# Attention with a feed-forward gate: a new order of score tiles, six of them early, and other orders at both ends

## What was changed

1. Six instead of four score tiles of the next batch are computed at the end of an iteration, between the `pv` matmuls. `KEY_PARTS` follows, so the keys are normalised in parts of 6 and 7 tiles.
2. Tile 12 moves into the bank of tile 10, and tile 11 is alone in the last bank and is scored last. The last maximum therefore covers 128 partitions of 256 columns (before, 65 partitions). It needs one score after the pair's maximum.
3. `receptance_and_key` becomes `key_product` and `receptance`, with tile 10 between them. Queries come before `transpose_y` on TensorE, before `copy_y` on ScalarE.
4. The Newton steps, the transpose of the deviations and the line through HBM run for `b + 2` at the end of an iteration, not for `b + 1` in it.
5. The variances of the two output norms are scaled on VectorE (`variance`) instead of GpSimd.
6. Head: statistics before the gate's constants; the first keys in four parts, transposed between the first scores; 44 clock products become 20 and 10, with some in iteration 0. Tail: clock products (`keep_clock_up`), receptance in a bank of its own, and mix, square and final sum of the last batch's key branch on VectorE. A clock product is a matmul of the identity whose output nobody reads.

The core of the diff:

```diff
-EARLY = 4
+EARLY = 6
+SCORE_ORDER = tuple(range(10)) + (12, 10, 11)
+BANK_TILES = ((0, 1), (2, 3), (4, 5), (6, 7), (8, 9), (10, 12), (11,))
@@ sync, iteration
-                    do(write_line, nxt)
-                    do(read_rows, nxt)
-                do(load_keys, new)
-                do(load_raw, b.shift(RAW_AHEAD))
-                do(store, old)
+                        do(load_keys, new)
+                        do(load_raw, ahead)
+                        do(load_queries, ahead)
+                    do(write_line, new)
+                    do(store, old)
+                    do(read_rows, new)
@@ gpsimd, iteration
-                do(newton, nxt)
...
                 do(root, prev, 1)
-                do(final, old)
+                do(newton, new)
+                if not is_last(old):
+                    do(final, old)
@@ tensor, iteration
-                for i in range(EARLY, 6):
-                    do(scores, b, i)
-                do(transpose_y, old)
                 do(scores, b, 6)
                 do(queries, nxt)
-                for i in range(7, 10):
+                do(transpose_y, old)
+                for i in (7, 8, 9, 12):
                     do(scores, b, i)
-                do(receptance_and_key, old)
-                for i in range(10, KT):
-                    do(scores, b, i)
+                do(key_product, old)
+                do(scores, b, 10)
+                do(receptance, old)
+                do(scores, b, 11)
-                    for n in range(0, 4):
+                    for n in range(0, 3):
                         do(pv, prev, 1, n)
                     do(transpose_tops, b)
-                    for n in range(4, 10):
+                    if b.known and b.n == 0:
+                        keep_clock_up(n_ps, 5)
+                    for n in range(3, 8):
                         do(pv, prev, 1, n)
                     do(transpose_top_cols, b)
-                    for n in range(10, KT):
+                    for n in range(8, 11):
                         do(pv, prev, 1, n)
                 for n in range(BANKS):
                     do(shift_scores, b, n)
+                    for n in range(11, KT):
+                        do(pv, prev, 1, n)
-                do(transpose_queries, nxt)
+                    do(transpose_queries, nxt)
                     for n in range(0, 3):
                         do(pv, b, 0, n)
                     do(value, old)
@@ scalar, iteration
-                do(copy_y, old)
                 do(queries, nxt)
+                do(copy_y, old)
...
-                do(normalise_x1, prev)
-                do(begin_tops, nxt)
-                do(roots, new)
+                    do(roots, new)
+                    do(normalise_x1, prev)
+                    do(begin_tops, nxt)
@@ vector, maximum_of_last
-                r = rows(KT - 1)
-                nc.vector.tensor_tensor(joined[0:r, :], joined[0:r, :], scores_at(KT - 1)[0:r, :],
-                                        ALU.max).then_inc(tops_joined, 1)
+                nc.vector.tensor_tensor(joined[:, :], joined[:, :], scores_at(SCORE_ORDER[-1]), ALU.max).then_inc(tops_joined, 1)
@@ vector, iteration
+                if is_last(old):
+                    last_mix_of_key()
+                    last_key_squared()
-                do(maximum, b, 1)
-                do(maximum, b, 2)
-                    do(turn_rstd, nxt)
-                do(maximum, b, 3)
-                do(maximum, b, 4)
+                for bank in range(1, 5):
+                    do(maximum, b, bank)
                 do(statistics_x, new)
                 do(statistics, new, range(0, 2))
                 do(maximum, b, 5)
                 do(join_maxima, b)
                 do(maximum_of_last, b)
                 do(statistics, new, range(2, 3))
                 do(split_maximum, b)
                 do(statistics, new, range(3, 5))
+                    do(normalise_keys, nxt, 0)
                 do(read_values, prev, 1)
                 do(plus_b3, prev)
                 do(statistics_o, prev)
+                do(variance, prev, 0)
                 do(centre_o, prev)
-                    do(normalise_keys, nxt, 0)
                 do(add_residual, prev)
                 do(statistics_x1, prev)
+                do(variance, prev, 1)
+                do(statistics, new, range(5, PAIRS - 1))
+                do(shift_x1, prev)
                     do(normalise_keys, nxt, 1)
-                do(shift_x1, prev)
-                do(statistics, new, range(5, PAIRS - 1))
                 do(gated_value, old)
+                if not (b.known and b.n == -1):
+                    do(turn_rstd, new)
```

More of the change, by code:

```diff
@@ L178, in build, with is_last, receptance_at @@
         half_ps = s_ps[BANKS - 1][:, SQ:2 * SQ]
+        def is_last(c):
+            return c.known and c.n == B - 1
         def u_at(c, t):
-            return s_ps[0][:, 0:DV] if c.known and c.n == B - 1 and t == 1 else n_ps[:, 0:DV]
+            return s_ps[0][:, 0:DV] if is_last(c) and t == 1 else n_ps[:, 0:DV]
+        def receptance_at(c):
+            return s_ps[3][:, 0:SQ] if is_last(c) else n_ps[:, SQ:2 * SQ]
+        FIRST_PARTS = tuple((lo, min(lo + 4, KT)) for lo in range(0, KT, 4))
         consts_in = sem("consts_in")
@@ L254, in build, with bank_of @@
         COMBINED, K_RSTD = 6, 5
-        TOP_STEPS = BANKS - 1
+        TOP_STEPS = 6
         block = stack.enter_context(nc.Block())
+        def bank_of(i):
+            return next(bank for bank, tiles in enumerate(BANK_TILES) if i in tiles)
         def scores_at(i):
-            return s_ps[i // 2][:, (i % 2) * SQ:(i % 2 + 1) * SQ]
+            half = BANK_TILES[bank_of(i)].index(i)
+            return s_ps[bank_of(i)][:, half * SQ:(half + 1) * SQ]
         def exponentials_of(bank):
-            return 1 + max(PV_ORDER.index(i) for i in (2 * bank, 2 * bank + 1) if i < KT)
+            return 1 + max(PV_ORDER.index(i) for i in BANK_TILES[bank])
         def row_group(i):
@@ L280, in build @@
         MEAN, SQUARES = 1, 2
-        PV_ORDER = [i for bank in BANK_ORDER for i in (2 * bank, 2 * bank + 1) if i < KT]
+        PV_ORDER = [i for bank in BANK_ORDER for i in BANK_TILES[bank]]
         @block.sync
@@ L332, in iteration @@
             def iteration(b):
-                nxt, new, old = b.shift(1), b.shift(2), b.shift(-2)
+                old, new, ahead = b.shift(-2), b.shift(2), b.shift(RAW_AHEAD)
                 if b.known and b.n == -AHEAD:
+                    load_queries(new)
                     load_first_raw()
-                do(load_queries, new)
-                if nxt.known and nxt.n == 0:
+                    load_raw(ahead)
+                    load_queries(ahead)
                     no_line_for_first()
                 else:
-                    do(write_line, nxt)
-                    do(read_rows, nxt)
-                if not (new.known and new.n == 0):
-                    do(load_keys, new)
-                do(load_raw, b.shift(RAW_AHEAD))
-                do(store, old)
+                    if b.known and b.n == -1:
+                        load_raw(ahead)
+                        load_queries(ahead)
+                        load_keys(new)
+                    else:
+                        do(load_keys, new)
[4 more added lines that the diff above has]
+                    do(read_rows, new)
             run_pipeline(sp, iteration)
@@ L428, in mix @@
                 pool.wait_ge(y_evac, c.upto(2, which + 1))
-                if which == 0:
-                    if not c.first(1):
-                        pool.wait_ge(rk_done, c.upto(1, 0))
+                if (which == 0 or is_last(c)) and not c.first(1):
+                    pool.wait_ge(rk_done, c.upto(1, 0))
                 to, rest, part = ((mixed_k, rest_k, part_k), (mixed_r, rest_r, part_r))[which]
@@ L459, in root @@
             def root(c, which):
[L460 to L464, removed]
+                ve, r = ((ve4, r4), (ve5, r5))[which]
+                pool.wait_ge(eps_added, c.upto(2, which + 1))
                 if which == 0 and not c.first(1):
@@ L502, in scores @@
                     pe.wait_ge(q_done, c.upto(1, 1))
[L503 to L507, removed]
+                if c.first(1):
+                    pe.wait_ge(first_keys, i // 4 + 1)
+                else:
+                    for n, (lo, _) in enumerate(KEY_PARTS):
+                        if i == lo:
+                            pe.wait_ge(keys_done, c.upto(NK, n + 1))
+                bank = bank_of(i)
+                begins = all(SCORE_ORDER.index(i) <= SCORE_ORDER.index(other) for other in BANK_TILES[bank])
+                if begins and not c.first(1):
                     pe.wait_ge(exp_done, c.shift(-1).upto(KT, exponentials_of(bank)))
@@ L534, in shift_scores @@
                 bank, group = BANK_ORDER[n], row_group(n)
-                tiles = min(2, KT - 2 * bank)
+                tiles = len(BANK_TILES[bank])
```

(136 more changed lines are left out.)

68 lines of the change are left out of this document (46 added, 22 removed).

## What the kernel has to compute

```python
# x (16, 256, 128), ctx (16, 1601, 128)
q = layernorm(layernorm(x), ln1); k = layernorm(ctx, ln2); v = layernorm(ctx, ln3)
p = softmax(q @ k.T / inv_scale)
x = x + tanh(g_xattn) * layernorm(p @ v, ln4)
y = layernorm(x); y_prev = y shifted by one row (zeros first)
xr = mu_r * y + (1 - mu_r) * y_prev;  xk = mu_k * y + (1 - mu_k) * y_prev
r = sigmoid(xr @ W_r.T);  k = xk @ W_k.T
x = x + tanh(g_ffn) * r * (square(relu(k)) @ W_v.T)
```

## The kernel as it stood

| | before |
|---|---|
| median of 3 runs, us | 319.77 |
| profiled execution, us | 321.18 |
| its span, us | 319.2 |
| TensorE matmul / weight load busy | 281.6 us (88%) / 239.1 us (75%) |
| VectorE / ScalarE / GpSimd busy | 230.2 us (72%) / 199.4 us (62%) / 133.1 us (42%) |
| DMA | 46.76 MB, mean 147 GB/s |
| chain that ended last | PE 49%, DVE 18%, POOL 11%, issue 10%, ACT 5%, DMA 2% |

### Profiler output for the unedited kernel

One profiled execution on the slowest core, in us unless ns is written; L12 is line 12 of the kernel. 1 busy time (PEld: TensorE's weight loads), 2 busy tenths in 40 slices (PEclk: granted clock), 3 DMA queues, 4 the chain that ended last, 5 costly groups with the idle time before them and its releaser, 6 DMA issues.

```text
span 319.2 us, 6590 instructions
## 1 busy us (share of the span) xinstructions
PE 281.6 (88%) x1813; PEld 239.1 (75%) x1813; DVE 230.2 (72%) x598; ACT 199.4 (62%) x535; POOL 133.1 (42%) x319
## 2 busy tenths in 40 slices
PE   7975988989898999999898989999999989899733
PEld 7964877878787877778787878787878878787722
DVE  0868378787878878878878788788888786675520
ACT  1241807766684858677676858485767666666652
POOL 1152033617253553636172635446362717150451
PEclk9979599999999999999999999999999999999955
DMA  7935639182746466483928474655738260200000
GB/s 189 347 83 136 220 73 273 55 250 85 225 131 214 131 170 203 106 260 98 254 77 232 134 190 145 188 179 142 233 97 271 76 198 18 109 16 2 17 16 17
DMA packets 50746, 46.76 MB, mean 147 GB/s; under 512 B 3872, under 2 KB 48544, under 8 KB 50720
## 3 DMA queue, kind: packets, MB, share of 16 engines
q1 hardware_dynamic: 50144, 45.73, 49.4%
q10 hardware_dynamic: 576, 0.73, 0.9%
HBM read 44.11 MB, written 2.34 MB: 146 GB/s over the span
## 4 chain that ended last, share of the span: by engine, by line
PE 49%; DVE 18%; POOL 11%; issue 10%; ACT 5%; DMA 2%; POOLq 1%; DVEq 1%; SPq 0%; ACTq 0%
PE n_ps L561 18%; PE s_ps L513 15%; PE s_ps L496 6%; POOL r L473 4%; DVE tops L951 3%; POOL ve L471 3%; PE n_ps L614 3%; PE n_ps L617 2%; DVE joined L957 2%; DVE joined L963 2%; DVE stats L904 2%; DMA xq<-in_x 2%; DVE o L1002 2%; POOL mixed_k L433 1%; DVE x L1027 1%
## 5 line engine op out<-in xcount | busy, mean ns | idle before, releaser
L561 PE MATMUL n_ps<-raw,probs 65*128 65x130 f32 (+1 forms) x806 | 114.5, 279 | 0.3 <-ACT probs L764 0.3
L513 PE MATMUL s_ps<-q,keys_t 128*128 128x256 f32 x416 | 111.7, 385 | 2.4 <-issue 1.8
L561 PEld LDWEIGHTS n_ps<-raw,probs 65*128 65x128 f32 (+1 forms) x806 | 108.9, 193 | 5.2 <-DVE o L995 0.7
L764 ACT ACTIVATE probs<-s_ps,log_rstd 128x256 f32<-128x256 f32 x208 | 79.3, 509 | 10.7 <-PE s_ps L536 10.7
L513 PEld LDWEIGHTS s_ps<-q,keys_t 128*128 128x128 f32 x416 | 70.5, 192 | 9.6 <-DVE keys_t L939 2.2
L471 POOL TENSOR_SCALAR ve<-st 128x2 f32<-128x2 f32 x32 | 19.1, 596 | 108.5 <-DVE st L1011 86.1
L951 DVE TENSOR_TENSOR tops<-tops,s_ps 128x512 f32<-128x512 f32 x80 | 54.8, 684 | 11.5 <-PE s_ps L513 7.8
L904 DVE BATCH_NORM_STATS2 stats<-raw 128x6 f32<-128x256 f32 x112 | 41.8, 414 | 0.0
L939 DVE TENSOR_TENSOR keys_t<-ct,rstd_rows 128x512 f32<-128x512 f32 (+1 forms) x30 | 30.4, 1017 | 0.5 <-DMA rstd_rows<-rstd_line 0.5
L473 POOL TENSOR_TENSOR r<-ve,minus_half 128x2 f32<-128x2 f32 x32 | 22.1, 690 | 2.7
L747 ACT ACTIVATE s_ps<-zeros 128x256 f32<-128x256 f32 x16 | 6.2, 387 | 27.0 <-DVE top L970 27.0
(11 more groups left out here) (105 smaller groups left out, 418.7 us busy)
## 6 DMA issues: line engine op xcount, KB each, us to landing
raw<-in_ctx SPq DMA_DIRECT2D x15, 832.0 KB, 7.3
ct<-in_ctx_t SPq DMA_DIRECT2D x15, 832.0 KB, 7.7
rstd_rows<-rstd_line SPq DMA_DIRECT2D x15, 832.0 KB, 6.3
xq<-in_x SPq DMA_DIRECT2D x16, 128.0 KB, 2.7
xt<-in_x_t SPq DMA_DIRECT2D x16, 128.0 KB, 2.6
out_x<-result SPq DMA_DIRECT2D x16, 128.0 KB, 1.9
raw<-in_ctx SPq DMA_DIRECT2D x1, 448.0 KB, 7.2
raw<-in_ctx SPq DMA_DIRECT2D x1, 384.0 KB, 3.6
```

What stands on the lines that cost most here:

```text
L513: nc.tensor.matmul(scores_at(i), keys_t[p][:, i * P:(i + 1) * P], q[p][:, :], start=i % 2 == 0, stop=True, skip_group_check=True).then_inc ...
L561: last = nc.tensor.matmul(u_at(c, t), probs[c.parity][0:r, i, t * P:(t + 1) * P], raw[c.place][0:r, i, :], start=n == 0, stop=n == KT - 1, ...
L764: nc.scalar.activation(probs[p][:, i, :], scores_at(i), ACT.Exp, bias=log_rstd[p][:, i:i + 1]).then_inc(exp_done, 1)
```

## Expected

TensorE was taken as nearest its limit, busy 16.3 of 17.5 us a batch, so only hand-over waits could be won: 319.8 - 8.4 (loop) - 1.5 (early clock) - 1.4 (last 18 us) = 308.5 us, between 303 and 315.

## Measured

Run time went up by 4.5%.

The changed kernel takes 334.83 us (median of 4 runs, 333.65 to 336.41) where the kernel before takes 320.03 us beside it: the ratio is 1.0453, with a 95% interval from 1.0395 to 1.0511. The profiled execution was the fastest of the four, 333.65 us, with a span of 331.2 us.

A forecast was written before the change was run, and what follows sets the result against it.

The forecast's parts named there:

- 0.6 us off each of 14 batches: Steady loop: shorter hand-over waits of TensorE, less new ones, save 0.6 us in each of about 14 batches, 8.4 us.
- the old waits of TensorE: Steady loop, three batches before the change: 1.6 us for joined maxima, 1.1 for the first exponential, 0.8 for normalised keys.
- 0.8 us for the joined maxima: Loop after the change: TensorE still waits some 0.8 us for the joined maxima.
- 4.4 us against 3.8: Before the pair's maximum: VectorE's value read, four maxima and three statistics take about 4.4 us; TensorE arrives in about 3.8.
- the transposes of the queries no longer stand right behind the first exponential: Loop, TensorE: query transposes no longer wait at once behind the first exponential; a gain without a size of its own.
- their line no longer stops VectorE: Loop, VectorE: the deviations' line no longer stops it; a gain without a size of its own.
- strongest way to slower: Transpose of deviations, last in VectorE's order, waits for GpSimd, delaying every maximum 0.8 us a batch; slower overall 0.05.
- The rival: The slower case: deviations' transpose waits for GpSimd's Newton steps; with gains lost, about 324 us; slower overall 0.05.
- The maximum of the pair that starts behind tile 10: Loop: the pair's 0.70 us maximum starts after tile 10, beside receptance and tile 11, not behind both tiles (0.88 us).
- Head and tail: Both ends: about 1.5 us off between 26 and 43 us, and about 1.4 us off in the last 18 us.
- the 1.5 us: Between 26 and 43 us: added clock products return about 1.5 of 3.4 us lost at an average granted clock of 0.80.

## Looking back

### Why the prediction was wrong

**The outcome.** 308.5 us was forecast, faster than before at 0.93; the changed kernel takes 334.83 us, 4.5% slower.

**The main cause.** The new order took away the work that lay between an engine's read of the one shared PSUM bank (`n_ps`) and TensorE's next write to it, or between a mixed input and its use. A batch in the middle of the loop grew from 17.5 to 18.7 us, with no more work on TensorE (279.6 us busy in all against 281.6). With three pieces of order put back, and nothing else of the change undone, the kernel took 312.82 us instead of 334.83, a middle batch 17.0 us, and the 15 batches between the first and last maximum 255.6 us instead of 276.1. The three pieces alone brought: the queries back behind the transposes of `y`, with `y` copied first, 12.5 us in 15 batches (321.93 us in all); the transpose of the deviations, which waits for GpSimd, behind VectorE's value read instead of ahead of it, 10.6 us (323.93); the last two value products back ahead of the shifts of the scores, 7.5 us (325.31).

**The step that failed: 0.6 us off each of 14 batches.** The sum took away the old waits of TensorE (joined maxima, first exponential, keys) and weighed only one new one, 0.8 us for the joined maxima. It had VectorE reach the pair's maximum after TensorE, at 4.4 us against 3.8. In the batch of the trace it was the other way round: VectorE waited 0.41 us there for tile 10, and in the middle of the loop TensorE doesn't wait for the joined maxima at all. It waits, in every batch, about 0.9 us before the queries, 0.5 for the key's mixed input, 0.6 for ScalarE's read of the receptance and 0.5 for VectorE's second value read: 2.5 us where the kernel before waits about 1.0. The prediction put all four at nothing. Each could be asked for from the order and the kernel before: for every move of a matmul that writes the shared bank, who reads it last, and what does TensorE do in the meantime? The queries need VectorE's value read, about 0.5 us of work behind the last value product; before the change tiles 4 and 5, the transposes of `y` and tile 6 stood between that product and the queries, and after it tile 6 alone (0.6 us). The prediction counted as a gain that the transposes of the queries no longer stand right behind the first exponential; the same move took away what hid the second value read, and undoing it made the kernel faster (325.31 us).

**The deviations.** The forecast said that their line no longer stops VectorE, and had the opposite as its strongest way to slower: 0.8 us a batch. The second was right: VectorE's wait for GpSimd's Newton steps went from about 0.7 us a batch to 1.1, and putting the transpose behind the value read gave 0.7 us a batch, close to that price. What it delays is TensorE's queries, through the value read, and it is one of three parts of the loss. The rival's time, 324 us, doesn't follow from its price: 0.8 us in 14 batches on 319.8, less the 2.9 us at both ends, gives 328.

**What was right.** The maximum of the pair that starts behind tile 10 is a gain: with receptance put back ahead of tile 10, the changed kernel took 339.9 us, and its 15 batches 5.3 us more. With the three pieces put back, the rest of the change gives 0.5 us in a middle batch (17.5 to 17.0), close to the 0.6 that was forecast, and 5.1 us in all 15 (260.7 to 255.6), since the first of them got longer.

**Right in part by luck.** Head and tail were forecast at 2.9 us less and gave 3.4. The stretch from the last maximum to the end is 2.0 us shorter, with a granted clock of 0.99 instead of 0.61 in the last 18 us; how much of that is the clock and how much the other edits of the tail was not taken apart. At the head, the forecast had the 1.5 us come from a higher clock between 26 and 43 us. The clock did rise there, from 0.80 to 1.00, but the step between the first two maxima stayed at 17.8 us. What was gained, 1.4 us, lies ahead of the first maximum, where the mean clock is 0.94 in both kernels.

**What stays open.** The three parts overlap (30.6 us alone, 20.5 together), and how much of each is the same wait was taken apart only for the value products, whose earlier place also cuts the wait of the queries from 9.1 to 2.1 us. Six early tiles alone in the kernel before left the middle of the loop at 17.5 us a batch, yet that kernel took 324.98 us against 320.32; its profile has a lower clock at the end, but why the clock fell sooner there was not tried.

### What to carry to other kernels

In a pipeline of in-order engines, list for each buffer with several users who reads it last and what work lies between that read and the next write. A reordering that shortens one chain is priced only when this list has been made again for every operation that moved. Put an operation that waits for a slow engine behind, not ahead of, the read that another engine waits for: here that swap alone was worth 11 us of 335.

### What the hardware showed unexpectedly

A small GpSimd operation took five times as long beside a VectorE product of two operands in SBUF. The first Newton step on GpSimd (half of the variances, 128x13) took 1.10 us in a batch of the changed kernel, where it started 0.05 us after the 1.08 us product of the keys and ended 0.07 us after it. Over the run its shortest was 0.21 us and its median 1.10, while in the kernel before, where it met no such product, all 16 took 0.21 us. In the kernel after:

```profile
L405 POOL TENSOR_SCALAR half_var<-stats x16: 206/1099/1156, 12.7 to 278.5; 128x13 f32<-128x13 f32 x16
```

In the kernel before, this operation and another small one of GpSimd, the variances of 128x2:

```profile
L381 POOL TENSOR_SCALAR half_var<-stats x16: 206/211/212, 15.4 to 267.2; 128x13 f32<-128x13 f32 x16
...
L471 POOL TENSOR_SCALAR ve<-st x32: 181/218/1112, 51.9 to 306.5; 128x2 f32<-128x2 f32 x32
```

The second one shows the same thing before the change: the 14 of its 32 that started beside a product of the keys took 1.1 us, the other 18 about 0.2. An operation that met such a product ended some 0.06 us after it, whenever it had started: in the changed kernel one that began 0.30 us into the product took 0.83 us instead of 1.10. Beside a maximum of VectorE that reads one operand from SBUF and one from PSUM, as 12 times in the kernel before, the Newton step took its 0.21 us. In the changed kernel this delays the steps that the transpose of the deviations waits for by about 0.7 us a batch, an estimate: the step took 0.9 us longer, but the next one also needs ScalarE's first root, which was done at 168.25 us, and it started at 169.03. The Trainium skill (SBUF — State Buffer, section "Who interferes with whom") says that a VectorE operation with two SBUF inputs takes its second input through a read interface that it shares with GpSimd, and so contends with a GpSimd operation that reads SBUF, and that the order of issue decides which of them blocks. The trace agrees, with 1.10 us beside the 1.08 us product. No run here moved the product away from the Newton step, so the link is read from the times alone, in both kernels.
